# Alternating seven-product and plain pairs throughout, with the weights' low parts made from negated high parts and an accumulating DMA

## The chip, the cores and the metric

The kernel runs on one core of one Trainium2 chip. The metric is the device time of one execution in microseconds; less is better. The core has a matrix engine (TensorE, PE in the profile, with its weight loads as PEld), a vector engine (VectorE, DVE), an activation engine (ScalarE, ACT), GpSimd (POOL), and SyncE (SP), which here only issues DMAs. Matrix products are summed in PSUM banks; all other tiles lie in SBUF.

## The reference

Two batches of 512 rows with 5120 features go through the same first layer of 256 units; the results are joined and go through three small layers:

```python
out1 = white_features @ w_in.T + b_in
out2 = black_features @ w_in.T + b_in
x = _clipped_relu(jnp.concatenate([out1, out2], axis=1))
x = _clipped_relu(x @ w_h1.T + b_h1)
x = _clipped_relu(x @ w_h2.T + b_h2)
return x @ w_out.T + b_out
```

All is float32. The first layer is nearly all of the work: 5120 features, 256 units, 1024 columns of batch.

## The kernel before

**Layout.** The host lays `features` out as 5120 rows of 1280 columns: 256 of weights (W), 512 of the white batch, 512 of the black one. 256 rows are a *pair*: two tiles (t = 0, 1) of 128 rows, side by side in one SBUF buffer of 128 x 2560. There are 20 pairs. `raw` has four buffers for loaded pairs, `hi` and `lo` have six *slots* each.

**Three products for one.** To keep precision, each number is split in a high part, its value rounded to the type float32r (`hi`, made by a copy on ScalarE, `high_part`, L213), and a low part, the number less its high part (`lo`, a subtraction on VectorE, `low_part`, L265). TensorE then sums hi x hi, hi x lo and lo x hi.

**Two kinds of pairs.** `KINDS` (L27) names them. A plain pair ("P") multiplies the two weight halves of each tile with both batch sides: 4 products of 128 x 128 by 128 x 512 for each tile, three times for the parts, so 24 matmuls (`tile`, L389; L386 is their line). A seven-product pair ("S", after Strassen's scheme) takes the 2 x 2 blocks that the two tiles, the two weight halves and the two sides make, and computes 7 products of sums of blocks in place of 8: 21 matmuls (`strassen_pair`, L420; line L425). Its sums `sums` are made by VectorE (L315 to L326), rounded by ScalarE (L250, L252), and their low part is made by VectorE (L338). An S pair takes two slots, one for the plain blocks and one for the sums; a P pair takes one. `part_slots` gives the slots in turn, `slots_free_at[p]` the number of pairs that TensorE must have finished (`pairs_used`) before pair p may write its slots.

**Order.** The order of each engine is written out by hand: all engines go through the pairs in ascending order and wait on semaphores. SyncE loads pair p into `raw[p % 4]` as soon as VectorE has made the low parts of pair p - 4 from it (L186 to L198). In a plain pair ScalarE makes two high parts, one for each tile, and VectorE from pair 6 on (`BY_TILE`) one low part over all 2560 columns (L295). In an S pair ScalarE makes the high part of the plain blocks, then waits for VectorE's sums; VectorE makes the sums, the low part of the plain blocks (two instructions, 128 and 1792 columns), and the low part of the sums. `first_s` = 4 and `last_s` = 18 are the first and the last S pair; pair 4 is loaded in two halves.

**The end.** Seven products accumulate in banks q1, q5, q6, q7 and in the four banks `x_acc`. After pair 18 VectorE joins them into `x_acc` (L339 to L365): a copy of q1 is added to bank 2 (`join`, L343), then v = q6 - q1 and u = q5 + v, join of bank 0, c21 = q7 - v, join of bank 3, c22 = u - q7, join of bank 1. TensorE adds the plain pair 19 (`final`, L500 to L510) bank by bank in the order 2, 0, 3, 1, each after its join. VectorE then clips each bank in two halves (L371), TensorE makes the products of the second layer from them (L517), and two tiny layers and the store follow.

## Time and profile before

| | us |
|---|---|
| median of 3 runs | 116.6 |
| lowest, highest | 115.96, 116.61 |
| the profiled execution | 116.23 |
| span of its trace, first to last instruction | 114.4 |

The profile is that of one execution. All times in it count from the start of the span; the span leaves out 1.83 us of the profiled execution's own time. Busy time is the time in which an engine has an instruction of computing in work; waits, branches and the issue of a DMA don't count. In a timeline consecutive instructions of one kind are merged into a row (xcount), and a row's duration runs from its first start to its last end. A note in brackets names idle time ahead of it and what ended it.

### The profile page before, as it was taken

How to read it: one execution, taken by the hardware profiler on the slowest of the kernel's cores; microseconds unless marked ns; L12 is line 12 of the kernel's file. 1: busy time of each engine (PE TensorE's matmuls, PEld its weight loads, DVE VectorE, ACT ScalarE, POOL GpSimd, SP SyncE). 2: the span in 40 equal slices, each digit the busy share in tenths (PEclk: the TensorE clock that was granted, in tenths of full speed). 3: DMA queues.
4: the chain of work that ended last, by engine and by line, in shares of the span. 5: the costliest groups of instructions: out<-in, count | busy, mean ns of one | idle time of the engine just before them, and what ended most of it. 6: DMA issues, size and time to landing. Idle time of an engine off the chain costs nothing.

```text
span 114.4 us, 1343 instructions
## 1 busy us (share of the span) xinstructions
PE 110.5 (97%) x531; PEld 91.4 (80%) x531; DVE 103.2 (90%) x101; ACT 64.2 (56%) x64; POOL 0.2 (0%) x4
## 2 busy tenths in 40 slices
PE   7899999999999999999999999999999999999981
PEld 7888888888888888888888888888888888888850
DVE  0468899999999999999999999999999999998962
ACT  4449874599904996079509931991399059131000
POOL 0000000000000000000000000000000000000000
PEclk9999999999999999999999999999999999999999
DMA  3999999999699684895938576775860000000000
GB/s 67 422 399 406 424 421 433 415 437 422 276 319 412 233 333 124 365 419 168 390 103 358 154 304 179 288 229 229 265 241 0 0 0 0 0 0 6 0 0 1
DMA packets 4342, 26.44 MB, mean 231 GB/s; under 512 B 748, under 2 KB 1008, under 8 KB 2416
## 3 DMA queue, kind: packets, MB, share of 16 engines
q1 hardware_dynamic: 4192, 26.22, 59.6%
q10 hardware_dynamic: 144, 0.13, 0.4%
q8 instruction: 4, 0.07, 0.2%
q14 instruction: 2, 0.02, 0.0%
HBM read 26.35 MB, written 0.00 MB: 230 GB/s over the span
## 4 chain that ended last, share of the span: by engine, by line
PE 93%; DMA 3%; DVE 1%; issue 0%; ACT 0%
PE x_acc L386 62%; PE q L425 17%; PE x_acc L425 12%; DMA raw<-features 3%; PE q L517 1%; PE q L529 0%; ACT hi L214 0%; PE q L532 0%; DVE y L377 0%; DVE h_act L373 0%; DVE h_act L375 0%
## 5 line engine op out<-in xcount | busy, mean ns | idle before, releaser
L266 DVE TENSOR_TENSOR lo<-raw,hi 128x2560 fp32r<-128x2560 f32 (+6 forms) x38 | 53.3, 1434 | 2.3 <-ACT hi L214 2.0
L214 ACT ACTIVATE hi<-raw 128x1280 fp32r<-128x1280 f32 (+5 forms) x45 | 43.9, 1032 | 6.1 <-DMA raw<-features 5.9
L386 PE MATMUL x_acc<-lo,hi 128*128 128x512 f32 x104 | 32.7, 389 | 0.0
L386 PE MATMUL x_acc<-hi 128*128 128x512 f32 (+1 forms) x106 | 28.9, 389 | 0.3 <-ACT hi L214 0.3
L386 PE MATMUL x_acc<-hi,lo 128*128 128x512 f32 x104 | 29.1, 389 | 0.0
L250 ACT ACTIVATE hi<-sums 128x1280 fp32r<-128x1280 f32 x7 | 8.9, 1276 | 26.7 <-DVE sums L322 26.7
L386 PEld LDWEIGHTS x_acc<-hi 128*128 128x128 f32 x106 | 20.0, 192 | 4.5 <-DVE hi L270 0.5
L386 PEld LDWEIGHTS x_acc<-lo,hi 128*128 128x128 f32 x104 | 19.5, 188 | 4.1
L386 PEld LDWEIGHTS x_acc<-hi,lo 128*128 128x128 f32 x104 | 19.4, 188 | 4.0
L338 DVE TENSOR_TENSOR lo<-sums,hi 128x2560 fp32r<-128x2560 f32 x7 | 19.7, 2819 | 0.2 <-ACT hi L252 0.2
L425 PE MATMUL q<-hi,lo 128*128 128x512 f32 x28 | 8.9, 389 | 0.0
L425 PE MATMUL q<-lo,hi 128*128 128x512 f32 x28 | 8.9, 389 | 0.0
L252 ACT ACTIVATE hi<-sums 128x1280 fp32r<-128x1280 f32 x7 | 8.8, 1259 | 0.0
L425 PE MATMUL q<-hi 128*128 128x512 f32 x28 | 8.6, 389 | 0.0
L318 DVE TENSOR_TENSOR sums<-raw 128x1024 f32<-128x1024 f32 x6 | 7.3, 1218 | 0.0
L425 PE MATMUL x_acc<-lo,hi 128*128 128x512 f32 x21 | 7.2, 389 | 0.0
L425 PE MATMUL x_acc<-hi,lo 128*128 128x512 f32 x21 | 7.2, 389 | 0.0
L425 PE MATMUL x_acc<-hi 128*128 128x512 f32 x21 | 7.0, 389 | 0.0
L425 PEld LDWEIGHTS q<-lo,hi 128*128 128x128 f32 x28 | 5.3, 188 | 1.1
L425 PEld LDWEIGHTS q<-hi,lo 128*128 128x128 f32 x28 | 5.3, 188 | 1.1
L425 PEld LDWEIGHTS q<-hi 128*128 128x128 f32 x28 | 5.3, 188 | 1.1
L322 DVE TENSOR_TENSOR sums<-sums,raw 128x640 f32<-128x640 f32 x7 | 5.8, 825 | 0.2
(36 smaller groups left out, 47.8 us busy)
## 6 DMA issues: line engine op xcount, KB each, us to landing
raw<-features SPq DMA_DIRECT2D x15, 1280.0 KB, 5.5
raw<-features SPq DMA_DIRECT2D x9, 640.0 KB, 9.7
raw<-features SPq DMA_DIRECT2D x2, 256.0 KB, 3.6
par<-params SPq DMA_DIRECT2D x1, 131.0 KB, 5.5
raw<-features ACTq DMA_DIRECT2D x1, 128.0 KB, 3.3
h_bias<-bias_rows SPq DMA_DIRECT2D x2, 0.5 KB
y_bias<-bias_rows SPq DMA_DIRECT2D x1, 0.0 KB
out<-y SPq DMA_DIRECT2D x1, 2.0 KB
```

The source lines that it names most:

```text
L214: act.activation(hi[s][:, cols], raw[r][:, cols], ACT.Copy).then_inc(signal, 1)
L250: act.activation(hi[summed][:, 0:D2.stop], sums[:, 0:D2.stop], ACT.Copy).then_inc(sums_hi, 1)
L252: act.activation(hi[summed][:, D2.stop:D4.stop], sums[:, D2.stop:D4.stop], ACT.Copy).then_inc(sums_hi, 1)
L266: dve.tensor_tensor(lo[s][:, cols], raw[r][:, cols], hi[s][:, cols].bitcast(F32), ALU.subtract).then_inc(signal, n)
L318: dve.tensor_tensor(by_half[:, :, D1], b11_b22, b12_twice, ALU.add).then_inc(sums_made, 1)
L322: dve.tensor_tensor(sums[:, SB.start:D2.stop], sums[:, SC.start:D1.stop], x[:, A22.start:B22.stop], ALU.add).then_inc(sums_made, 1)
L338: dve.tensor_tensor(lo[summed][:, :], sums[:, :], hi[summed][:, :].bitcast(F32), ALU.subtract).then_inc(sums_lo, 1)
L386: return pe.matmul(x_acc[b][:, cols], w_part[s][:, at(t, slice(half * P, (half + 1) * P))], x_part[s][:, at(t, x_cols)], start=start, stop ...
L425: return pe.matmul(bank[:, :], w_part[w_slot][:, w], x_part[x_slot][:, x], start=start, stop=stop, skip_group_check=True)
L517: last = pe.matmul(h1_acc[j * units:(j + 1) * units, 0:P], par[:, b * units:(b + 1) * units], x_act[:, b, j * quarter:(j + 1) * quarter], ...
```

## The change

`KINDS` becomes P P P P S P S P ... S P: after pair 3 seven-product pairs and plain ones take turns. The eight plain pairs after pair 4 (5, 7, ... 19) are in the new list `by_dma`. For them:

- VectorE makes low parts of the 2048 feature columns alone, not of the 512 weight columns.
- ScalarE writes the negated high part of the weights into the weight columns of the `lo` slot (`negated_weights`), within the S pair ahead. In pair 4 it does so behind the copies of the sums, in all others in front of them. It waits there for the load of pair p+1 and for its slot.
- GpSimd, which did nothing but set four constants before, then issues a DMA that reads the weights of that pair from DRAM once more, 256 KB, and adds them to what stands in `lo`. The weights less their high part are the low part.
- TensorE's order in such a pair (`features_pair`): for each tile four hi x hi and four hi x lo products, then a wait for that DMA (`weights_lo`), and the eight products of the low weights last. Pair 19 waits for it as well.

```diff
-KINDS = "PPPPSPPSPPSPSPSPSPSP"
+KINDS = "PPPPSPSPSPSPSPSPSPSP"
...
+    by_dma = [p for p in range(first_s, pairs) if KINDS[p] == "P"]
+
+    def landings(p):
+        return 16 * (by_dma.index(p) // 2 + 1)
...
+            def negated_weights(p):
+                s, r = part_slots[p][0], p % RAW_SLOTS
+                act.wait_ge(pair_loaded[r], loads(p))
+                if slots_free_at[p]:
+                    act.wait_ge(pairs_used, slots_free_at[p])
+                act.activation(weights(lo[s]), weights(raw[r]), ACT.Copy, scale=-1.0).then_inc(weights_negated, 1)
...
-                if slots_free_at[p]:
+                if slots_free_at[p] and p not in by_dma:
                     act.wait_ge(pairs_used, slots_free_at[p])
...
+                    if p != first_s:
+                        negated_weights(p + 1)
                     act.wait_ge(sums_made, made + 3)
                     act.activation(hi[summed][:, 0:D2.stop], sums[:, 0:D2.stop], ACT.Copy).then_inc(sums_hi, 1)
                     act.wait_ge(sums_made, made + 5)
                     act.activation(hi[summed][:, D2.stop:D4.stop], sums[:, D2.stop:D4.stop], ACT.Copy).then_inc(sums_hi, 1)
+                    if p == first_s:
+                        negated_weights(p + 1)
...
-                            low_part(part_slots[p][0], r, at(t, ALL), lo_ready)
+                            low_part(part_slots[p][0], r, at(t, FEATURES if p in by_dma else ALL), lo_ready)
...
-                        low_part(part_slots[p][0], r, slice(0, pair_width), lo_ready, TC)
+                        s = part_slots[p][0]
+                        dve.tensor_tensor(features_of(lo[s]), features_of(raw[r]), features_of(hi[s]).bitcast(F32),
+                                          ALU.subtract).then_inc(lo_ready, TC)
...
+        @block.gpsimd
+        def _(pool):
+            for n, p in enumerate(by_dma):
+                pool.wait_ge(weights_negated, n + 1)
+                pool.dma_start(weights(lo[part_slots[p][0]]),
+                               pair_dram[p].rearrange("p (t n) -> p t n", t=TC)[:, :, W].bitcast(F32R),
+                               accum_op=ALU.add).then_inc(weights_lo[n % 2], 16)
...
+            def features_pair(p):
+                for t in range(TC):
+                    pe.wait_ge(hi_ready, tiles_split(p, t))
+                    for b in WHITE_BLOCKS + BLACK_BLOCKS:
+                        product(b, hi, hi, p, t)
+                    pe.wait_ge(lo_ready, tiles_split(p, t))
+                    for b in WHITE_BLOCKS + BLACK_BLOCKS:
+                        product(b, hi, lo, p, t)
+                pe.wait_ge(weights_lo[by_dma.index(p) % 2], landings(p))
+                for t in range(TC):
+                    for b in WHITE_BLOCKS + BLACK_BLOCKS:
+                        last = product(b, lo, hi, p, t, stop=(p == last_s - 1 and t == TC - 1 and b == 1))
+                return last
...
                 if n == 0:
                     pe.wait_ge(lo_ready, tiles_split(final, TC - 1))
+                    pe.wait_ge(weights_lo[by_dma.index(final) % 2], landings(final))
```

How the instructions stand in a row on ScalarE, from the copies of pair 4's sums to those of the next seven-product pair, before (pair 5 in slot 0 from raw1, pair 6 in slot 1 from raw2, then the plain blocks of pair 7):

```order
L250 ACTIVATE hi5<-sums 128x1280
L252 ACTIVATE hi5<-sums 128x1280
L214 ACTIVATE hi0<-raw1 128x1280 x2
L214 ACTIVATE hi1<-raw2 128x1280 x2
L214 ACTIVATE hi2<-raw3 128x128
L214 ACTIVATE hi2<-raw3 128x1792
L250 ACTIVATE hi3<-sums 128x1280
L252 ACTIVATE hi3<-sums 128x1280
```

and after (L240 is the negation, L233 the high part, L279 and L281 the copies of the sums):

```order
L279 ACTIVATE hi5<-sums 128x1280
L281 ACTIVATE hi5<-sums 128x1280
L240 ACTIVATE lo0<-raw1 128x2x256
L233 ACTIVATE hi0<-raw1 128x1280 x2
L233 ACTIVATE hi1<-raw2 128x128
L233 ACTIVATE hi1<-raw2 128x1792
L240 ACTIVATE lo3<-raw3 128x2x256
L279 ACTIVATE hi2<-sums 128x1280
L281 ACTIVATE hi2<-sums 128x1280
```

Pair 6 is now the seven-product pair, and the negation for pair 7 (slot 3, raw3) stands in front of the copies of pair 6's sums.

VectorE before, from the low part of the sums of pair 18 through the plain pair 19 into the joins:

```order
L338 TENSOR_TENSOR lo1<-sums,hi1 128x2560
L266 TENSOR_TENSOR lo2<-raw3,hi2 128x2560
L344 SCALAR_TENSOR_TENSOR x_acc2<-q1_copy,par,x_acc2 128x512
L353 TENSOR_TENSOR sums<-q6,q1_copy 128x512
L356 TENSOR_TENSOR sums<-q5,sums 128x512
```

and after (L371 is the low part of the sums, L327 that of the features alone):

```order
L371 TENSOR_TENSOR lo2<-sums,hi2 128x2560
L327 TENSOR_TENSOR lo3<-raw3,hi3 128x2x1024
L377 SCALAR_TENSOR_TENSOR x_acc2<-q1_copy,par,x_acc2 128x512
L386 TENSOR_TENSOR sums<-q6,q1_copy 128x512
L389 TENSOR_TENSOR sums<-q5,sums 128x512
```

Nothing has changed places there; the plain pair's one instruction is two pieces of 1024 columns.

## Rows read from the trace of the kernel before

**Rows 1.** The page: busy us and share of each engine; granted clock in tenths

```profile
PE 110.5 (97%) x531; PEld 91.4 (80%) x531; DVE 103.2 (90%) x101; ACT 64.2 (56%) x64; POOL 0.2 (0%) x4
...
PEclk9999999999999999999999999999999999999999
```

**Rows 2.** Chain that ended last, by time: start us, us, what

```profile
31.96 10.88 PE x_acc L386 x48
...
93.84 5.44 PE x_acc L386 x24
...
104.04 5.44 PE x_acc L386 x24
109.48 1.28 PE q L517 x32
```

**Rows 3.** Timeline of VectorE: start us, us, line, op, tile; pairs 5 to 12

```profile
27.78 5.62 DVE L266 TENSOR_TENSOR lo<-raw,hi 128x1280 fp32r<-128x1280 f32 x3
33.32 0.42 DVE L315 TENSOR_TENSOR sums<-raw 128x256 f32<-128x256 f32 x1
...
46.93 0.42 DVE L315 TENSOR_TENSOR sums<-raw 128x256 f32<-128x256 f32 x1
...
55.06 2.82 DVE L266 TENSOR_TENSOR lo<-raw,hi 128x2560 fp32r<-128x2560 f32 x1
57.79 0.42 DVE L315 TENSOR_TENSOR sums<-raw 128x256 f32<-128x256 f32 x1
```

**Rows 4.** Groups of VectorE by form: count, busy us, mean ns, idle before

```profile
L266 DVE TENSOR_TENSOR lo<-raw,hi 128x2560 fp32r<-128x2560 f32 x8 | 22.5, 2819 | 0.0
...
L266 DVE TENSOR_TENSOR lo<-raw,hi 128x1280 fp32r<-128x1280 f32 x7 | 10.3, 1489 | 0.7 <-ACT hi L214 0.4
...
L318 DVE TENSOR_TENSOR sums<-raw 128x1024 f32<-128x1024 f32 x6 | 7.3, 1218 | 0.0
```

**Rows 5.** Timeline of VectorE at the end, from pair 19's low part

```profile
98.53 2.82 DVE L266 TENSOR_TENSOR lo<-raw,hi 128x2560 fp32r<-128x2560 f32 x1
101.42 0.76 DVE L344 SCALAR_TENSOR_TENSOR x_acc<-q_copy,par,x_acc 128x512 f32<-128x512 f32 x1
102.33 0.69 DVE L353 TENSOR_TENSOR sums<-q,q_copy 128x512 f32<-128x512 f32 x1 [0.16 <-PE q L425]
103.13 0.69 DVE L356 TENSOR_TENSOR sums<-q,sums 128x512 f32<-128x512 f32 x1
104.08 0.75 DVE L344 SCALAR_TENSOR_TENSOR x_acc<-sums,par,x_acc 128x512 f32<-128x512 f32 x1 [0.26 <-PE x_acc L425]
...
106.84 0.76 DVE L344 SCALAR_TENSOR_TENSOR x_acc<-sums,par,x_acc 128x512 f32<-128x512 f32 x1
107.51 2.77 DVE L371 TENSOR_SCALAR x_act<-x_acc 128x256 f32<-128x256 f32 x8
```

**Rows 6.** ScalarE: timeline of two stretches, and one group by form

```profile
24.84 6.75 ACT L214 ACTIVATE hi<-raw 128x1280 fp32r<-128x1280 f32 x6
...
49.37 1.27 ACT L250 ACTIVATE hi<-sums 128x1280 fp32r<-128x1280 f32 x1 [4.53 <-DVE sums L322]
50.55 1.26 ACT L252 ACTIVATE hi<-sums 128x1280 fp32r<-128x1280 f32 x1
51.72 4.21 ACT L214 ACTIVATE hi<-raw 128x1280 fp32r<-128x1280 f32 x4
...
L214 ACT ACTIVATE hi<-raw 128x512 fp32r<-128x512 f32 x5 | 3.1, 619 | 0.0
```

**Rows 7.** DMA issues: KB each, median us to landing; one group's issue in ns

```profile
raw<-features SPq DMA_DIRECT2D x15, 1280.0 KB, 5.5
raw<-features SPq DMA_DIRECT2D x9, 640.0 KB, 9.7
raw<-features SPq DMA_DIRECT2D x2, 256.0 KB, 3.6
...
L181 SPq DMA_DIRECT2D raw<-features x2: 403/418/433, 0.7 to 1.2; - x2
```

More of the change, by code:

```diff
@@ L58, in build @@
     SIDES = (WHITE, BLACK)
+    FEATURES = slice(hidden, width)
     WHITE_0 = slice(hidden, hidden + batch // 2)
@@ L89, in tiles_split @@
         return TC * KINDS[EARLY:p].count("P") + t + 1
+    by_dma = [p for p in range(first_s, pairs) if KINDS[p] == "P"]
+    def landings(p):
+        return 16 * (by_dma.index(p) // 2 + 1)
     assert not slots_free_at[first_s]
+    for p, q in zip(by_dma, by_dma[2:]):
+        assert slots_free_at[q] > p
     def loads(p):
@@ L136, in build @@
         pair_loaded = [sem(f"pair_loaded{s}") for s in range(RAW_SLOTS)]
+        weights_negated = sem("weights_negated")
+        weights_lo = [sem(f"weights_lo{n}") for n in range(2)]
         params_loaded = sem("params_loaded")
@@ L172, in build, with features_of, weights @@
         block = ctx.enter_context(nc.Block())
+        def features_of(tensor):
+            return tensor[:, :].rearrange("p (t n) -> p t n", t=TC)[:, :, FEATURES]
+        def weights(tensor):
+            return tensor[:, :].rearrange("p (t n) -> p t n", t=TC)[:, :, W]
         def at(t, cols):
@@ L387, in product, with tile @@
                                  x_part[s][:, at(t, x_cols)], start=start, stop=stop, skip_group_check=True)
-            def tile(p, t, stop=False):
+            def features_pair(p):
[11 more added lines that the diff above has]
+                return last
+            def tile(p, t):
                 pe.wait_ge(hi_ready, tiles_split(p, t))
@@ L396, in tile @@
                 for b in WHITE_BLOCKS + BLACK_BLOCKS:
-                    product(b, lo, hi, p, t, stop=(stop and b == 1))
+                    product(b, lo, hi, p, t)
                 for b in BLACK_BLOCKS:
@@ L492, in _ @@
             for p in range(EARLY, final):
-                if KINDS[p] == "P":
+                if p in by_dma:
+                    features_pair(p).then_inc(pairs_used, 1)
+                elif KINDS[p] == "P":
                     tile(p, 0)
-                    tile(p, 1, stop=(p == last_s - 1)).then_inc(pairs_used, 1)
+                    tile(p, 1).then_inc(pairs_used, 1)
                 else:
```

## The prediction

> **What bounds the kernel now.** The page's busy shares come first: TensorE 97% and VectorE 90% of the span, ScalarE 56%, at a granted clock of full speed throughout (2.4 GHz, the upper of its two levels) [rows 1]. Then the chain that ended last, in order of time: from 31.96 us on it is TensorE alone, without a gap. A plain pair takes 24 matmuls and 5.44 us, so one matmul costs 5.44/24 = 0.2267 us; pair 18, of the seven-product kind, starts at 93.84 + 5.44 = 99.28 and ends at 104.04, so 21 matmuls take 4.76 us [rows 2]. By that view alone TensorE is the bound and everything else is hidden.
>
> The VectorE timeline says how thin that cover is. VectorE has no idle time between 27.78 and 101.3. A seven-product pair occupies it from its first sum to the next plain pair, 46.93 to 55.06 = 8.13 us, and a plain pair of one instruction from 55.06 to 57.79 = 2.73 us [rows 3]. (The busy time of that instruction is 2.819 us [rows 4]; consecutive instructions overlap by 0.09 us, so I count from start to start.) A turn of one seven-product and one plain pair is 10.86 us on VectorE and 5.44 + 4.76 = 10.20 us on TensorE. VectorE loses 0.66 us in each such turn and lives on the lead from the early plain pairs. After pair 19's low part it still has eight steps of the end to do and then clips: it waits for TensorE 0.16 and 0.26 us, starts the eight clipping instructions (L371) at 107.51 and runs them in one piece of 2.77 us, to 110.28 [rows 5]. The first-layer products of TensorE start at 109.48 [rows 2], but the last of them needs the last clip. So in the last 7 us both engines arrive together, and a later VectorE shows in the end one for one.
>
> **The change part by part.**
>
> *One more seven-product pair.* Before there are seven such pairs (4, 7, 10, 12, 14, 16, 18), after it eight (4, 6, 8, ... 18). TensorE saves 24 - 21 = 3 matmuls, 3 x 0.2267 = 0.68 us. VectorE gains one pair of 8.13 and loses one of 2.73: +5.40 us.
>
> *Weights left out of VectorE's low parts.* All eight plain pairs after pair 4 (5, 7, ... 19) subtract 2048 columns in place of 2560. The rows give 2.819 us for 2560 and 1.489 for 1280 columns [rows 4], so 1.330/1280 = 1.039 ns for one column, and 512 columns less are 0.53 us less: 8 x 0.53 = 4.26 us saved. The one instruction now has two pieces of 1024 columns. By the slope it takes 2.29 us busy, 2.20 us from start to start. If it cost as much as two instructions of 1024 columns, each would take 1.13 from start to start (27.78 to 33.32 are 5.54 us; less the 2.73 of pair 6 and halved, 1.40 for 1280 columns; less 0.27 for 256 of them, 1.13), in all 0.07 us more on each of seven pairs, 0.5 us. Nothing in the rows would make it faster than the slope. I take the slope, since a two-piece sum of 1024 columns (L318) takes 1.218 us [rows 4] and the slope gives 1.489 - 0.266 = 1.223.
>
> *Sum on VectorE:* +5.40 - 4.26 = +1.14 us. Against the trace: the sums' low part of pair 4 ends at 27.78 as before. Pair 5 in two instructions takes 2.27, to 30.05. A turn is then 8.13 + 2.20 = 10.33 us. Pair 18 starts on VectorE at 30.05 + 6 x 10.33 = 92.0, its low parts are there at 100.2, and pair 19's are done at 102.4 (before: 98.53 + 2.73 = 101.26).
>
> *Does TensorE stall before that?* It starts pair 6 at 31.96 + 5.44 = 37.40 and pair 18 at 37.40 + 6 x 10.20 = 98.6, 0.68 us earlier than before. It needs a pair's low parts of the sums 11 matmuls in: pair 6 at 39.9 (VectorE ready at 38.2), pair 18 at 101.1 (ready at 100.2). The lead shrinks from 1.7 to 0.9 us and does not run out. So TensorE's 0.68 us arrive at the end of pair 18, at 103.36 instead of 104.04.
>
> *Where it goes.* VectorE's end chain begins when pair 19's low part is done, 102.4, and now finds all that it waited for: pair 18's plain part ended at 100.0 and ScalarE's copy 0.6 later. In the order of [rows 5], from start to start and without the two waits: join of bank 2 at 102.4, v sum 103.1, u sum 103.9, join 0 at 104.6. From join 0 to join 1 it is 106.84 - 104.08 = 2.76 us and to the clips 3.43, so join 1 stands at 107.4 and the clips run from 108.05 (before: 107.51). TensorE, free at 103.36, does bank 2 to 104.7, waits for join 0 until 105.4, and ends bank 1 at 109.7; the clips of bank 1 are reached by VectorE only at 108.05 + 6 x 0.346 = 110.1, so VectorE stays the later one. The eight clips end at 110.8 instead of 110.28, and what follows is unchanged: **+0.55 us**. (Of the +1.14, some 0.6 is taken up by waits that VectorE had at the end.)
>
> *ScalarE.* Each negation copies 512 columns: 0.62 us by the row of that size [rows 6], 8 x 0.62 = 5.0 us. It stands in front of the copies of the sums, before which ScalarE idled 4.53 us in a turn [rows 6]: hidden. Behind it in the queue are those copies, for which TensorE and VectorE wait, so the two waits that it brings count: that pair p+1 is loaded, and that pair p-3 is used. ScalarE comes to it 1.9 us before VectorE begins pair p's sums (51.72 + 4.21 = 55.93 against 57.79). VectorE frees the raw buffer of p+1 a turn, 10.3 us, before those sums, and a load lands 5.5 us after its issue [rows 7], so it is there 4.8 us before them. TensorE begins pair p 7.35 us after VectorE does (37.40 against 30.05) and has ended pair p-3 10.20 before that, so 2.9 us before the sums. Both waits are over when ScalarE arrives, the second by 1 us only. If the cover of 4.5 us were gone, 0.6 us in each turn would delay the sums.
>
> *The accumulating DMA.* No row shows one, nor a DMA issued by GpSimd. 256 KB are added to SBUF, eight times, issued by an engine that issues none before. For pair 5 the negation begins where ScalarE began that pair's high parts, 24.84 [rows 6], and ends at 25.5; TensorE needs the result 16 matmuls into the pair, 31.96 + 3.63 = 35.6. That is 10.1 us of cover. Later it is 13 to 17: ScalarE has negated 1.3 us before VectorE starts pair p's sums, and TensorE needs the result 7.35 + 4.76 + 3.63 us after that start, pair 19's at about 103.8 against 90.7. The nearest rows are 3.6 us to landing for 256 KB, and 9.7 us for the 640 KB loads that queue at the start [rows 7]. Cost at the one end 0; at the other, were it three times as late as the 3.6 us, under 1 us, once, at pair 5. I take 0, by the row of its size. The 2 MB more (8 x 256 KB) are 8% of the 25.6 MB that the loads bring in by [rows 7].
>
> Here the Trainium skill speaks to a step that the trace cannot. "DMA: Bandwidth & Descriptors", section on the anatomy of one DMA on the GpSimd path, fits 2.0 us plus the bytes over 436 GB/s; by that an estimate for 256 KB is 2.6 us. "Collectives: The Full Stack", on why a reduction runs at half the rate, says that the add needs two source reads. Doubled, the estimate is 3.2 us. No run here shows it yet; the sum stays at zero by either.
>
> *GpSimd's own work.* It has to issue the eight DMAs while VectorE runs at its limit. If that costs VectorE nothing, 0. If VectorE stood still for as long as the longest kind of issue of SyncE's queue, 0.43 us [rows 7], for each of eight, 3.4 us, and all of it would reach the end. I take 0, as the subtraction of 2560 columns takes 2.82 us at 55.06, with loads under way, and at 98.53 [rows 3, 5], but this is the weakest step.
>
> The skill's "SBUF — State Buffer", section on port contention, states that a VectorE instruction with two SBUF inputs contends with a GpSimd instruction that reads SBUF and not with one that only writes it. Nearly all of VectorE's work here has two SBUF inputs. By that rule the cost is zero if descriptors are only written, and of the size of the second rival below if they also read; no row of before can tell.
>
> *Time.* The profiled execution took 116.23 us for a span of 114.4. With 0.55 more it would take 116.8. The median of the runs is 116.6, so the median after should be 117.1, +0.5%. A measurement of this kernel can tell about 1% from no change.
>
> **Rivals.**
>
> 1. *TensorE sets the pace to the end: 115.9 us.* The chain speaks for it: TensorE alone over 95 us, and 3 matmuls fewer. It needs VectorE to be 1.2 us earlier than I sum, which no row gives. 10%.
>
> 2. *Slower: the eight DMAs of GpSimd hold VectorE up, 118.8 us.* Place: VectorE's low parts and sums from 25 to 100 us. Price: half of the 0.43 us for each, 1.7 us, on top of 117.1. It passes 1% from 0.08 us per DMA on, as the end follows VectorE one for one. At the full price 120.5. For it: nothing else on VectorE has any slack. Against: steady VectorE rows beside other DMA work. 20%.
>
> 3. *The accumulated weights come late: 118.0 us.* Two streams are read and the addition is done on the way. From 10.1 us on TensorE waits in pair 5, and since it has no slack in its own row it keeps the delay: at 12 us it ends pair 18 at 105.3, which is 1.2 us later than before, and the rest follows, 0.9 us above my sum. For it: the loads of the start are queued for 9.7 us. Against: at 25 us that queue is over. 6%.
>
> 4. *ScalarE stands in front of the negation with the copies of the sums behind it: 118.1 us.* VectorE needs those copies 5.3 us after it begins a pair's sums and has them at 4.9, so the negation may start as late as 1.8 us after that beginning. A load would have to take 12.5 us from its issue for that; 1 us in all beyond it gives the time. 4%.
>
> **How the numbers follow.** My forecast has 60%. From the bounds: 0.5 us for the form of the subtraction, and about 0.4 us for the spread of the runs (115.96 to 116.61), give its own range of 116.5 to 117.8. The first rival takes the lower end to 116.0, the second the upper to 118.8; outside remain the full price of rival 2 and the worst of 3. Faster by over 1% (below 115.4) would need more than the 0.68 us that TensorE can save: 4%. Slower by over 1% (above 117.8): most of rivals 2 to 4 and a little of the forecast, 26%. Within 1%: 70%.
>
> **What would show it.** Right: TensorE without a gap from pair 6 to pair 18, which ends near 103.4; a VectorE turn of 10.33 us; subtractions of 2 x 1024 columns at 2.29 us; pair 19's low part done at 102.4; a wait of TensorE of 0.7 us for VectorE's join of bank 0; clips from about 108.05; landings of GpSimd's DMAs well under 10 us; span 114.9. Wrong: VectorE instructions of unchanged size that last longer near GpSimd's issues (rival 2), TensorE waiting for the lo tiles from a DMA (3), idle time of ScalarE ahead of the negation put down to a load or to TensorE (4), or clips from 107.0 or earlier (1).

## The result and the profile after

The changed kernel takes 116.94 us (median of 12 runs) against 116.11 us of the kernel before (12 runs). The ratio is 1.0069, with a 95% interval of 1.0050 to 1.0088: slower by 0.8 us, 0.6 to 1.0. The forecast was 117.1 us, or 0.55 us above the profiled execution. (Ratios here and below compare executions on the same chip, and leave out those more than 1.5% above the fastest of their own kernel.) The profiled execution took 116.96 us for a span of 115.1; before it was 116.23 for 114.4. So about 1.8 us lie outside the span in both, and GpSimd's DMA queue adds nothing there.

The page of the changed kernel: span, busy time of the engines, and DMA queues.

```profile
span 115.1 us, 1365 instructions
...
PE 110.4 (96%) x528; PEld 90.0 (78%) x528; DVE 104.0 (90%) x108; ACT 70.1 (61%) x74; POOL 9.0 (8%) x12
...
q1 hardware_dynamic: 4192, 26.22, 62.2%
q0 software_dynamic: 2176, 2.10, 11.9%
```

Three matmuls fewer on TensorE, and hardly less busy time. A new queue, q0, brings GpSimd's 2.10 MB.

The end of the chain that ended last, in order of time (start us, us, what), answers to [rows 2]:

```profile
98.28 0.23 PE q L480
...
99.67 0.61 ACT q_copy L286
...
100.40 0.92 DVE lo L327
...
102.60 0.75 DVE x_acc L377
...
104.84 0.77 DVE x_acc L377
105.60 0.04 issue
105.64 4.45 PE x_acc L427 x18
110.09 1.39 PE q L575 x32
```

Before, this chain was TensorE alone from 31.96 to the small layers at the end (110.77). Now it leaves TensorE within pair 18 and runs over VectorE: pair 19's low part (L327), the joins (L377), and only then TensorE's last 18 matmuls. (The chain enters VectorE over ScalarE's copy of q1, L286, which ends at 100.28. That copy held nobody up: VectorE was busy without a gap until it began L327 at 100.40, and the first join, which needs the copy, comes at 102.60.)

VectorE's timeline, which answers to [rows 3, 5]: the start of pair 5, one turn (pairs 10 and 11), and the end.

```profile
28.00 2.35 DVE L297 TENSOR_TENSOR lo<-raw,hi 128x1024 fp32r<-128x1024 f32 x2
30.27 0.42 DVE L348 TENSOR_TENSOR sums<-raw 128x256 f32<-128x256 f32 x1
...
50.94 0.41 DVE L348 TENSOR_TENSOR sums<-raw 128x256 f32<-128x256 f32 x1
...
59.06 2.28 DVE L327 TENSOR_TENSOR lo<-raw,hi 128x2048 fp32r<-128x2048 f32 x1
61.27 0.42 DVE L348 TENSOR_TENSOR sums<-raw 128x256 f32<-128x256 f32 x1
...
100.40 2.28 DVE L327 TENSOR_TENSOR lo<-raw,hi 128x2048 fp32r<-128x2048 f32 x1
102.60 0.75 DVE L377 SCALAR_TENSOR_TENSOR x_acc<-q_copy,par,x_acc 128x512 f32<-128x512 f32 x1
...
104.84 0.75 DVE L377 SCALAR_TENSOR_TENSOR x_acc<-sums,par,x_acc 128x512 f32<-128x512 f32 x1
...
108.26 2.73 DVE L404 TENSOR_SCALAR x_act<-x_acc 128x256 f32<-128x256 f32 x8
```

Two things are to be seen. A turn, 50.94 to 61.27, is 10.33 us, where TensorE takes 10.20. And no row from pair 19's low part to the clips carries an idle note any more: VectorE does not wait for TensorE there, TensorE waits for VectorE. In TensorE's timeline that wait reads:

```profile
103.49 0.69 PE L427 MATMUL x_acc<-hi 128*128 128x512 f32 x2 [0.38 <-DVE x_acc L377]
...
105.64 0.73 PE L427 MATMUL x_acc<-hi 128*128 128x512 f32 x2 [0.56 <-DVE x_acc L377]
```

The DMA issues by line (KB each, median us to landing), against [rows 7]:

```profile
raw<-features SPq DMA_DIRECT2D x15, 1280.0 KB, 7.8
...
lo<-features POOLq DMA_DIRECT2D x8, 256.0 KB, 8.5
```

The accumulating DMAs land late, and the loads went from 5.5 to 7.8 us. None of it is in the chain, whose only DMA is the first load, as before.

### The profile page after: what moved, and what is told of

It is laid out like the page before. It is cut to its first block, busy times and chain, and to the rows that moved or that the text cites. A ratio compares the mean times of both kernels' runs of the same rounds, so it can differ in the third digit from the quotient of the medians.

```text
span 115.1 us, 1365 instructions
## 1 busy us (share of the span) xinstructions
PE 110.4 (96%) x528; PEld 90.0 (78%) x528; DVE 104.0 (90%) x108; ACT 70.1 (61%) x74; POOL 9.0 (8%) x12
## 3 DMA queue, kind: packets, MB, share of 16 engines
q0 software_dynamic: 2176, 2.10, 11.9%
## 4 chain that ended last, share of the span: by engine, by line
PE 88%; DVE 4%; DMA 3%; issue 2%; ACT 1%; DVEq 0%
PE x_acc L427 56%; PE q L480 17%; PE x_acc L480 13%; DMA raw<-features 3%; DVE x_acc L377 1%; PE q L575 1%; DVE lo L327 1%; DVE sums L389 1%; ACT q_copy L286 1%; DVE sums L386 1%; PE q L587 0%; ACT hi L233 0%; PE q L590 0%; DVE y L410 0%; DVE h_act L408 0%
## 5 line engine op out<-in xcount | busy, mean ns | idle before, releaser
L233 ACT ACTIVATE hi<-raw 128x1280 fp32r<-128x1280 f32 (+5 forms) x45 | 43.2, 1020 | 5.3 <-DMA raw<-features 5.3
L297 DVE TENSOR_TENSOR lo<-raw,hi 128x128 fp32r<-128x128 f32 (+6 forms) x32 | 32.6, 1053 | 2.6 <-ACT hi L233 2.3
L427 PE MATMUL x_acc<-lo,hi 128*128 128x512 f32 x96 | 28.0, 390 | 0.0
L427 PE MATMUL x_acc<-hi 128*128 128x512 f32 (+1 forms) x98 | 26.6, 388 | 1.1 <-DVE x_acc L377 0.9
L427 PE MATMUL x_acc<-hi,lo 128*128 128x512 f32 x96 | 25.9, 390 | 0.0
L279 ACT ACTIVATE hi<-sums 128x1280 fp32r<-128x1280 f32 x8 | 10.2, 1276 | 22.9 <-DVE sums L355 22.9
L371 DVE TENSOR_TENSOR lo<-sums,hi 128x2560 fp32r<-128x2560 f32 x8 | 22.5, 2818 | 0.2 <-ACT hi L281 0.2
L427 PEld LDWEIGHTS x_acc<-hi 128*128 128x128 f32 x98 | 17.9, 188 | 5.8 <-DVE x_acc L377 1.1
L427 PEld LDWEIGHTS x_acc<-lo,hi 128*128 128x128 f32 x96 | 17.9, 188 | 3.9 <-DVE lo L297 0.2
L327 DVE TENSOR_TENSOR lo<-raw,hi 128x2048 fp32r<-128x2048 f32 x7 | 16.0, 2282 | 0.0
L417 POOL DMA_DIRECT2D lo<-features x8 | 8.8, 1104 | 83.6 <-ACT lo L240 83.6
L281 ACT ACTIVATE hi<-sums 128x1280 fp32r<-128x1280 f32 x8 | 10.1, 1258 | 0.0
L480 PE MATMUL x_acc<-lo,hi 128*128 128x512 f32 x24 | 8.2, 390 | 0.0
L480 PE MATMUL x_acc<-hi,lo 128*128 128x512 f32 x24 | 8.2, 389 | 0.0
```

The costliest lines, as they stand in the source:

```text
L233: act.activation(hi[s][:, cols], raw[r][:, cols], ACT.Copy).then_inc(signal, 1)
L279: act.activation(hi[summed][:, 0:D2.stop], sums[:, 0:D2.stop], ACT.Copy).then_inc(sums_hi, 1)
L281: act.activation(hi[summed][:, D2.stop:D4.stop], sums[:, D2.stop:D4.stop], ACT.Copy).then_inc(sums_hi, 1)
L297: dve.tensor_tensor(lo[s][:, cols], raw[r][:, cols], hi[s][:, cols].bitcast(F32), ALU.subtract).then_inc(signal, n)
L327: dve.tensor_tensor(features_of(lo[s]), features_of(raw[r]), features_of(hi[s]).bitcast(F32), ALU.subtract).then_inc(lo_ready, TC)
L371: dve.tensor_tensor(lo[summed][:, :], sums[:, :], hi[summed][:, :].bitcast(F32), ALU.subtract).then_inc(sums_lo, 1)
```

## The experiments

The theory: VectorE has more work than TensorE in a turn, its lead is used up at pair 18, and from pair 19's low part on the end follows VectorE one for one; the DMAs and the negation are hidden. The rivals: GpSimd's DMAs take time from VectorE or hold up the loads; ScalarE's longer queue delays the sums; TensorE's count of matmuls decides.

### Eight seven-product pairs without the offload

```diff
-    by_dma = [p for p in range(first_s, pairs) if KINDS[p] == "P"]
+    by_dma = []
```

(all plain pairs take the code path of the kernel before on every engine, without `negated_weights` and without a wait for `weights_lo`)

> The order of pairs of the changed kernel (eight seven-product pairs), but VectorE subtracts all 2560 columns of every plain pair, with no negation and no accumulating DMA. My theory, that VectorE's total work sets the end: VectorE has 5.40 us more to do than before (8.13 - 2.73), of which about 0.6 is taken up by its waits at the end; +4.8 us, 120.9. Pair 19's low part ends near 106.7 in the trace and TensorE waits for lo of the sums in the last pairs. Rival, that TensorE's count of matmuls decides: 0.7 us less than before, 115.4.

It took 121.55 us (median of 4 executions) against 116.34 of before; the ratio is 1.0442 (1.0392 to 1.0491), 5.1 us slower, 4.6 to 5.7. The rival is out, and the 4.8 us expected lie inside the interval. VectorE's timeline in it:

```profile
28.77 2.89 DVE L297 TENSOR_TENSOR lo<-raw,hi 128x1280 fp32r<-128x1280 f32 x2
...
107.64 0.75 DVE L380 SCALAR_TENSOR_TENSOR x_acc<-q_copy,par,x_acc 128x512 f32<-128x512 f32 x1
```

From pair 5's low part to the first join are 78.87 us. Before they were 101.26 - 27.78 = 73.48 [rows 3, 5], and 73.48 + 5.40 = 78.88: the term is right to the hundredth. In this one execution VectorE came to pair 5 0.99 us later than before, since loads of the start landed later, and the clips begin at 113.30 in place of 107.51: 5.79 us, of which 4.80 are left without the late start. And the list of waits shows TensorE waiting in the pairs themselves:

```profile
PEld q L483 <- DVE lo L374: 5.1, 7, 0.8
```

### The offload without the eighth pair

```diff
-KINDS = "PPPPSPSPSPSPSPSPSPSP"
+KINDS = "PPPPSPPSPPSPSPSPSPSP"
...
+    by_dma = [p for p in range(first_s, pairs) if KINDS[p] == "P" and KINDS[p - 1] == "S"]
```

> The old order of pairs (seven seven-product pairs), but the seven plain pairs that follow one of them (5, 8, 11, 13, 15, 17, 19) get their weights' low part from negation and DMA; the plain pairs 6 and 9 stay with VectorE alone. VectorE has 7 x 0.53 = 3.7 us less to do than before. My theory: no change, 116.1 +- 0.3, because TensorE's end of pair 18 (104.04) opens the join of bank 0, and the joins and clips from there on (6.2 us) are the same chain as before. Rival, that VectorE's work as a whole was already the bound of the kernel before: 0.5 us or more faster.

116.39 us against 116.34, ratio 1.0012 (0.9986 to 1.0038): no difference, as the theory has it. VectorE at the end:

```profile
95.72 2.29 DVE L328 TENSOR_TENSOR lo<-raw,hi 128x2048 fp32r<-128x2048 f32 x1
101.04 0.75 DVE L380 SCALAR_TENSOR_TENSOR x_acc<-q_copy,par,x_acc 128x512 f32<-128x512 f32 x1 [3.04 <-ACT q_copy L286]
...
103.70 0.75 DVE L380 SCALAR_TENSOR_TENSOR x_acc<-sums,par,x_acc 128x512 f32<-128x512 f32 x1 [0.26 <-PE x_acc L483]
```

3.04 us of VectorE's time are idle ahead of the joins in this trace, and still the join of bank 0 stands at TensorE's end of pair 18. What VectorE saves is worth nothing while TensorE opens the joins.

The list of waits shows one thing more: in this kernel the wait in front of the negation is real.

```profile
ACT lo L240 <- PE x_acc L430: 11.0, 4, 3.0
```

The four stand in the alternating part (pairs 13, 15, 17, 19); one of 2.8 us for pair 11 comes on top. The first of the four in ScalarE's timeline, with the copies behind it:

```profile
58.20 0.63 ACT L240 ACTIVATE lo<-raw 128x512 fp32r<-128x512 f32 x1 [2.95 <-PE x_acc L430]
59.03 1.28 ACT L279 ACTIVATE hi<-sums 128x1280 fp32r<-128x1280 f32 x1 [0.20 <-DVE sums L358]
```

VectorE and ScalarE are further ahead of TensorE here, so ScalarE comes to the negation before TensorE has finished with the slot. Ahead of the copies only 0.20 to 0.74 us of idle time are left, where the changed kernel has 3.26. It is still hidden, but the faster VectorE is, the thinner this cover gets.

### The changed kernel without pair 19's low part

The low part of pair 19's features is left out, and with it TensorE's wait; TensorE multiplies what pair 15 left there.

```diff
-                    else:
+                    elif p != final:
                         dve.wait_ge(hi_ready, tiles_split(p, TC - 1))
...
-                    pe.wait_ge(lo_ready, tiles_split(final, TC - 1))
```

> The changed kernel, but VectorE makes no low part of pair 19's features (TensorE multiplies what pair 15 left in that slot); GpSimd's DMA and all else stay. It takes 2.2 us off VectorE just ahead of the joins. My theory: VectorE's lateness at the end is the whole loss, so now TensorE's end of pair 18, 0.68 us earlier than before, opens the joins: 0.65 us faster than before, 115.45, and 1.4 to 1.5 us faster than the changed kernel. Rival, that GpSimd's DMAs or the waits for them cost the time: it stays at or above the time of before, 116.1 to 116.9.

115.59 us against 116.34; ratio 0.9957 (0.9920 to 0.9993), 0.5 us faster than before (0.1 to 0.9), with all eight DMAs in place. The join of bank 0 stands at 103.25, and its idle note is back:

```profile
103.25 0.75 DVE L377 SCALAR_TENSOR_TENSOR x_acc<-sums,par,x_acc 128x512 f32<-128x512 f32 x1 [0.28 <-PE x_acc L480]
```

2.2 us less on VectorE just ahead of the joins turn the loss into a gain of the size of TensorE's three matmuls (0.68 us; the interval does not tell 0.5 from it).

### The changed kernel without the DMAs

GpSimd counts the semaphore up as soon as the weights are negated; the addition to the weights' low part is left out.

```diff
-                pool.dma_start(weights(lo[part_slots[p][0]]),
-                               pair_dram[p].rearrange("p (t n) -> p t n", t=TC)[:, :, W].bitcast(F32R),
-                               accum_op=ALU.add).then_inc(weights_lo[n % 2], 16)
+                pool.sem_inc(weights_lo[n % 2], 16)
```

> The changed kernel with GpSimd adding to the semaphore at once in place of issuing the eight accumulating DMAs; the addition to the weights' low part is left out. My theory: the DMAs cost nothing on the path, so the time is that of the changed kernel, 116.9 +- 0.3, while the loads land again in 5.5 us in place of 7.8. Rival, that GpSimd's descriptor work or the slower loads cost some of the 0.8 us: 116.1 to 116.5, and VectorE's pair 19 low part ends before 102.4.

117.01 us, ratio to before 1.0065 (1.0027 to 1.0102), the same as with the DMAs. Loads land in 5.6 us again. VectorE in it:

```profile
27.64 2.35 DVE L297 TENSOR_TENSOR lo<-raw,hi 128x1024 fp32r<-128x1024 f32 x2
...
102.24 0.75 DVE L377 SCALAR_TENSOR_TENSOR x_acc<-q_copy,par,x_acc 128x512 f32<-128x512 f32 x1
```

102.24 - 27.64 = 74.60 us, and with the DMAs 102.60 - 28.00 = 74.60. The rival put the mark at an absolute time (102.4), and 102.24 is before it; but the whole difference lies ahead of pair 5, where neither kernel has issued such a DMA. Over the stretch in which the DMAs run they cost VectorE nothing.

### Twice as many DMAs, and the changed kernel again

The first has one accumulating DMA for each tile, 16 of 128 KB; the second is the changed kernel as it is.

```diff
+                for t in range(TC):
+                    pool.dma_start(lo[part_slots[p][0]][:, at(t, W)], pair_dram[p, :, at(t, W)].bitcast(F32R),
+                                   accum_op=ALU.add).then_inc(weights_lo[n % 2], 16)
```

> The changed kernel with sixteen accumulating DMAs of 128 KB, one for each tile, in place of eight of 256 KB: GpSimd's issuing work about doubled. Theory: it costs VectorE nothing, as the kernel without these DMAs had the same VectorE times; its low parts of the sums stay at 2818 ns and the time at the changed kernel's, within 0.3 us. Rival, that GpSimd's issues take something from VectorE: 2818 ns rises, and the time by 0.1 us or more for each further DMA, 0.8 us or more in all.

> The changed kernel once more, beside the two above and the kernel before on the same chip. Theory: 0.55 us by the sum, 0.83 us by the first measurement; the ratio to before should be 1.005 to 1.007. If it comes below 1.003, the part of the first result above the sum was chance; if it repeats 1.007, VectorE's start of pair 5 or its time from there to the joins has to show a further 0.2 us against the kernel before.

The ratios to before were 1.0099 (1.0036 to 1.0162) for the sixteen and 1.0122 (1.0069 to 1.0176) for the changed kernel. They don't differ from each other, and the second is compatible with the first measurement, 1.0069, at the edge. But 1.0122 is above the 1.005 to 1.007 expected, and the single times show why it says too much. The six executions of the changed kernel fall in two groups, 116.76 to 117.03 and 118.18 to 118.29 us; of the kernel before nine lie at 115.69 to 116.59 and two at 117.56 and 117.74. The two late ones of before are left out of the ratio, the three late ones of the changed kernel are in it. Group against group the ratio of medians is 1.006 for the early and 1.005 for the late executions, 0.6 to 0.7 us. GpSimd's busy time for a turn's issues rose from 1.09 to 1.76 us, and VectorE's low part of the sums stayed:

```profile
L371 DVE TENSOR_TENSOR lo<-sums,hi 128x2560 fp32r<-128x2560 f32 x8 | 22.6, 2819 | 0.2 <-ACT hi L281 0.2
```

From pair 5 to the first join are 27.72 to 102.33, 74.61 us, where eight DMAs gave 74.60. The rival on VectorE is out.

The trace of the changed kernel again, a span of 116.5 us, shows where 1.3 us more can come from. ScalarE's timeline at the start:

```profile
3.91 1.26 ACT L233 ACTIVATE hi<-raw 128x256 fp32r<-128x256 f32 x3 [1.49 <-DMA raw<-features]
8.52 1.36 ACT L233 ACTIVATE hi<-raw 128x768 fp32r<-128x768 f32 x2 [3.35 <-DMA raw<-features]
```

and VectorE's start of pair 5 and of the joins:

```profile
29.30 2.35 DVE L297 TENSOR_TENSOR lo<-raw,hi 128x1024 fp32r<-128x1024 f32 x2
...
103.91 0.75 DVE L377 SCALAR_TENSOR_TENSOR x_acc<-q_copy,par,x_acc 128x512 f32<-128x512 f32 x1
```

ScalarE could start on the second tile at 8.52 only, where it had been 6.39 in the first trace (3.35 us of idle time in place of 0.93), VectorE reached pair 5 at 29.30, and 74.61 us later the joins. The expectation asked for a further 0.2 us on VectorE; what there is lies ahead of pair 5 (28.00 in the first trace, 27.78 in that of before), and it varies from one execution to the next with the first loads.

How often an execution starts late was not asked by any run. Of the kernel before 7 of 78 executions here took over 117.4 us, of the changed kernel 4 of 18 took over 118, and of the two versions with white features of pairs 17 and 19 by DMA, below, 10 of 21 were late ones. If the change makes late starts more frequent, it costs more on average than the ratios say; that stays open.

### The negation behind the copies

```diff
-                    if p != first_s:
-                        negated_weights(p + 1)
                     act.wait_ge(sums_made, made + 3)
...
-                    if p == first_s:
-                        negated_weights(p + 1)
+                    negated_weights(p + 1)
```

> The changed kernel, with every negation behind the copies of the sums (as in pair 4) in place of in front of them. Theory: both places are covered. ScalarE's high parts of pair p+1 come 0.5 us later, 7.7 us after pair p's sums begin, and VectorE wants them at 8.1: time as the changed kernel's, within 0.3 us, and no idle time of VectorE after 30 us. Rival, that the negation in front of the copies delays them and costs part of the 0.8 us: 0.3 us or more less than the changed kernel.

The ratio to before is 1.0095 (1.0032 to 1.0158), no different from the changed kernel beside it (1.0122). VectorE takes 103.99 - 29.39 = 74.60 us from pair 5 to the joins: the place of the negation costs it nothing, in front or behind. The interval is too wide to show 0.3 us by itself; the rows say that the rival on ScalarE is out.

The profiled execution, at 118.68 us, began late as the one above did, and shows one thing that no other did. Pair 5's negation stands behind the copies in the changed kernel too, so the edit does not touch it, but here its DMA took 11.0 us to land, and TensorE waited for it:

```profile
38.44 2.11 PE L424 MATMUL x_acc<-hi,lo 128*128 128x512 f32 x8 [1.16 <-DMA lo<-features]
```

From there on TensorE is late, and its end of pair 18 opens the join of bank 0 in place of VectorE; the time less VectorE's start of pair 5, 118.68 - 29.39 = 89.29 us, is 0.3 us longer than the 88.98 of the changed kernel's late execution. That is the third rival, in one execution, at the one pair where the cover was thin.

### White features by DMA too

The white half of the features of pair 19, then of pairs 17 and 19, goes the way of the weights: negated by ScalarE, completed by GpSimd's DMA. TensorE's products with them stand behind the wait for that DMA.

(`WIDE = (19,)` for pair 19 alone.)

```diff
+    WIDE = (17, 19)
+
+    def added(p):
+        return W_WHITE if p in WIDE else W
...
-                act.activation(weights(lo[s]), weights(raw[r]), ACT.Copy, scale=-1.0).then_inc(weights_negated, 1)
+                act.activation(by_tile_part(lo[s], added(p)), by_tile_part(raw[r], added(p)), ACT.Copy, scale=-1.0).then_inc(weights_negated, 1)
...
+                        cols = slice(added(p).stop, width)
+                        dve.tensor_tensor(by_tile_part(lo[s], cols), by_tile_part(raw[r], cols), by_tile_part(hi[s], cols).bitcast(F32),
```

> The changed kernel, with the white half of pair 19's features added to the weights that are negated by ScalarE and completed by GpSimd's DMA (768 columns of each tile, 768 KB), so VectorE subtracts 1024 columns there in place of 2048. Theory (the end follows VectorE one for one): 1024 x 1.039 ns = 1.06 us off VectorE ahead of the joins, join of bank 0 about 1.06 us earlier, time 1.0 to 1.1 us less than the changed kernel, 0.2 to 0.3 us less than before (about 115.9 where before is 116.1). Rival: the larger DMA (issued at about 93, needed at 103.8) lands later than 11 us after its issue, and TensorE waits for it; then the time stays at that of the changed kernel or above.

> The same for pairs 17 and 19: 2.1 us off VectorE. Theory: the gain stops where TensorE's end of pair 18 opens the join of bank 0, so not 2.1 but 1.4 us less than the changed kernel, 0.65 us less than before (115.45 where before is 116.1), as in the kernel without pair 19's low part; VectorE then waits again for TensorE before the joins. Rival, that VectorE goes on deciding: 2 us less than the changed kernel, 114.9; or that the larger DMAs hold the loads up and give the gain back.

Pair 19 alone: 115.91 us against 116.13, ratio 0.9992 (0.9959 to 1.0024). From pair 5 to the first join VectorE now takes 101.33 - 27.79 = 73.54 us, 1.06 less than 74.60, and the end followed it: the span is 113.9 where it was 115.1 (0.21 of that from the start); by the ratios it is 0.9 us less than the changed kernel, with 1.0 to 1.1 expected. Its one DMA of 768 KB landed in 6.9 us. Against before it is no measurable gain.

Pairs 17 and 19: ratio 0.9955 (0.9910 to 1.0000), the same as without pair 19's low part. It stands on a minority, though: of nine executions four took 115.13 to 115.37 us and five, late ones, 116.46 to 117.36, so the median of all nine, 116.46, is no better than the 116.13 of before. VectorE at the end:

```profile
99.33 1.22 DVE L330 TENSOR_TENSOR lo<-raw,hi 128x1024 fp32r<-128x1024 f32 x1
100.56 0.76 DVE L380 SCALAR_TENSOR_TENSOR x_acc<-q_copy,par,x_acc 128x512 f32<-128x512 f32 x1
...
103.22 0.76 DVE L380 SCALAR_TENSOR_TENSOR x_acc<-sums,par,x_acc 128x512 f32<-128x512 f32 x1 [0.26 <-PE x_acc L485]
```

The first 1.06 us pay in full, of the second only the part down to TensorE's end of pair 18. 2.1 us are saved on VectorE and 1.3 us gained in time (1.0069 to 0.9955): in between the bound changes hands.

### Fewer clips

```diff
+                parts = 2 if n == 3 else 1
```

(banks 2, 0 and 3 clipped by one instruction of 512 columns each)

> The same, and the clips of banks 2, 0 and 3 as one instruction of 512 columns each in place of two of 256. Theory: the chain from the join of bank 0 to the last clip is what ends last once TensorE sets its start; each merged clip saves some 0.07 us, so 0.15 to 0.2 us less than the kernel above, until TensorE's own end of bank 1 is the bound. Rival: later clips of the first halves delay TensorE's next products and nothing is gained.

Ratio to before 0.9945 (0.9912 to 0.9978), which does not differ from 0.9955. The gain did not come: VectorE's clips take 106.78 to 109.55 with three wide and two narrow instructions, 2.77 us as with eight (so in [rows 5]).

```profile
106.78 2.77 DVE L408 TENSOR_SCALAR x_act<-x_acc 128x512 f32<-128x512 f32 x5
```

TensorE ends pair 19 at 103.32 + 5.44 = 108.76, and the last two clips need that end. Both engines meet here, so shortening one of them gives nothing. Still, of the versions that leave nothing out this is the one whose interval lies wholly below the kernel before, by 0.2 to 0.9%. Five of its twelve executions were late ones (116.41 to 117.22 us); the median of all twelve is 115.62 against 116.13.

### Plain DMAs in place of accumulating ones

The DMAs write the weights over the negated values, so the low part of the weights is replaced by the weights themselves.

```diff
-                               accum_op=ALU.add).then_inc(weights_lo[n % 2], 16)
+                               ).then_inc(weights_lo[n % 2], 16)
```

> The changed kernel, but GpSimd's eight DMAs write the weights plainly in place of adding them (the low part of the weights is then the weights themselves). If the addition is what makes them land in 8.5 us beside loads, they land in 3 to 5 us here and the loads in under 6.5 us (7.8 with the addition); if it is the sharing of the queues with loads or the issue by GpSimd, both stay near 8. Time as the changed kernel's in either case.

The DMA rows of its page:

```profile
raw<-features SPq DMA_DIRECT2D x15, 1280.0 KB, 6.5
...
lo<-features POOLq DMA_DIRECT2D x8, 256.0 KB, 4.2
```

4.2 us for a plain one and 8.5 for an accumulating one of the same size, so the addition is about half of the landing time; the loads go from 5.5 (no such DMA) over 6.5 to 7.8 (the expectation had them under 6.5). The rival, that both stay near 8, is out. GpSimd's instruction is shorter too, 0.71 us in place of 1.09. This is one execution, a late one of 118.14 us: VectorE reached pair 5 at 29.14, and 118.14 - 29.14 = 89.00 us, as in the changed kernel (116.96 - 28.00 = 88.96).

## Why the prediction was right or wrong, step by step

**TensorE saves 0.68 us and delivers it at pair 18.** Right. It ends pair 18 about 1 us earlier in this trace (pair 18 begins at 98.28, before 99.28), 0.34 of it because pair 5 already began at 31.62. Where VectorE lets it through, about 0.5 us arrive in the measured time, by the kernels without pair 19's low part and with white features by DMA; the traces of the latter, below, show 0.70.

**VectorE has 1.14 us more to do.** Right, and the sharpest term: from pair 5's low part to the end of pair 19's, 73.48 us before and 102.60 - 28.00 = 74.60 after, +1.12. The subtraction of 2 x 1024 columns takes 2.28 us (forecast 2.29). Its two halves were shown apart: the eighth pair alone gives +5.39, so the offload takes back 4.27.

**The low parts come in time until pair 18.** Right, but closer than I had it: the lead of 0.9 us was about 0.3, as TensorE ran earlier and VectorE later than in the trace before, and once TensorE's weight load waits 0.18 us for the low part of the sums. In the kernel without pair 19's low part, where VectorE came to pair 5 at 28.11, it waits twice for it, 0.5 us in all. Another 0.1 us in a turn, 0.6 to 0.7 by pair 18, is by these numbers an estimate of what would have used the lead up and brought waits in the pairs, as in the kernel without the offload.

**At the end VectorE decides.** Right in kind and in the rows. Join of bank 0 to the clips is 3.42 us (3.43), and the wait of TensorE for that join is there: 0.56 us. I had it wait only there; it waits 0.38 us for the join of bank 2 as well. The clips end at 110.99, 0.71 us later than 110.28, where the sum said 0.55. 0.22 of the 0.71 is VectorE's later arrival at pair 5 (28.00 against 27.78), 0.49 is the rest. (The products at 109.48, which the prediction calls those of the first layer, are those of the second, L517; the argument is the same.)

**The size of the sum.** Forecast +0.55 us, measured +0.8 (0.6 to 1.0), just outside. The term that was mis-sized is the base, one execution of the kernel before. The traces show it when the time of each profiled execution is set against the moment at which the engine that bounds it began pair 5:

| kernel | time, us | pair 5 begins | difference |
|---|---|---|---|
| *VectorE opens the joins* | | on VectorE | |
| changed | 116.96 | 28.00 | 88.96 |
| changed, again | 118.28 | 29.30 | 88.98 |
| without the DMAs | 116.60 | 27.64 | 88.96 |
| sixteen DMAs | 116.67 | 27.72 | 88.95 |
| plain DMAs | 118.14 | 29.14 | 89.00 |
| white of 19 by DMA | 115.70 | 27.79 | 87.91 |
| without the offload | 121.95 | 28.77 | 93.18 |
| *TensorE opens the joins* | | on TensorE | |
| before | 116.23 | 31.80 | 84.43 |
| offload, seven S pairs | 115.87 | 31.42 | 84.45 |
| white of 17 and 19 by DMA | 115.35 | 31.62 | 83.73 |
| the same, fewer clips | 115.50 | 31.76 | 83.74 |

TensorE's starts here are those of its timeline, before and changed:

```profile
31.80 1.07 PE L386 MATMUL x_acc<-hi 128*128 128x512 f32 x4
```

```profile
31.45 1.07 PE L427 MATMUL x_acc<-hi 128*128 128x512 f32 x4
```

(The chain that ended last has the same moments at 31.96 and 31.62.) The first five rows, whose VectorE has the same work, agree to 0.05 us; 1.06 us less of it give 1.05. In the lower half before and the offload agree to 0.02, and the three matmuls are worth 0.70 us (forecast 0.68). (Two traces fit neither half, as TensorE waited within the pairs: without pair 19's low part, 84.01 by TensorE's start, and the negation behind the copies, 89.29 by VectorE's.) With the start of the trace of before, 27.78, the changed kernel takes 27.78 + 88.96 = 116.74, which is +0.51 us against 116.23: at equal starts the sum was right to 0.04. What it left out is that the kernel before hangs on TensorE's start and the changed kernel on VectorE's, and that the one trace of before had TensorE late (31.80; 31.37 to 31.76 in nine of the other twelve, 33.32 to 33.50 in three) and VectorE early (27.78; 27.64 to 28.11 in eight of the other twelve, 28.77 to 29.39 in four). From the medians, an estimate: 116.94 - 88.96 = 27.98 for the one and 116.11 - 84.43 = 31.68 for the other, which gives back the 0.8. That the usual start of the kernel before is 31.68 rests on this estimate, as there is only one trace of it.

The forecast of the time itself, 117.1 us, came within 0.2 of the 116.94 measured, and that is in part luck: its base, the median of three runs, 116.6, was 0.5 us above the 116.11 of twelve, and the increase was 0.3 us too small.

**ScalarE's negation is hidden.** Right: 0.61 us each, and 3.26 us of idle time left in a turn ahead of the copies of the sums. Its waits were over, as forecast; with the old order of pairs they are not (13.8 us in all for TensorE) and cost nothing either.

**The accumulating DMA.** The zero was right for the changed kernel, the duration wrong. I took 3.6 us to landing by the row of the same size, and it is 8.5 beside loads (4.4 for the last one, which has no load beside it). The step that failed is to price a DMA that adds by a plain one at a time when the queues are empty. The cover of 10.1 us at pair 5 shrank to 1.2 us to spare: issued at 26.0, landed in 8.0, needed at 31.62 + 3.63 = 35.2. One late execution of another kernel, with 11.0 us, used it up.

By the fit of the Trainium skill's "DMA: Bandwidth & Descriptors" (anatomy of one DMA on the GpSimd path) the estimate was 2.6 us; the plain DMAs beside loads measured 4.2. The Trainium skill's "Collectives: The Full Stack" (why ReduceScatter is half of AllGather) puts the halved rate of a reduction down to its two source reads. The landing times here, 8.5 against 4.2 us, stand in about that ratio, but that does not show the reason: with the same DMAs other kernels had medians of 6.6 to 8.8 us, and the queue's packets took 11.9% of the DMA engines' time against 8.5% for plain ones, 1.4 times. Both times are well above the estimates of 3.2 and 2.6 us, and the measurement decides.

**GpSimd's issues cost VectorE nothing.** Right, though I had called it the weakest step: 74.60 us without DMAs, 74.60 with eight, 74.61 with sixteen. An issue takes GpSimd 1.09 us, not the 0.43 with which I bounded it. The Trainium skill's "SBUF — State Buffer" (who interferes with whom) says that a VectorE instruction with two SBUF inputs contends with GpSimd's reads of SBUF and not with its writes. VectorE's low parts are of that kind and show no contention in these traces, so by that rule the issue does not read SBUF, or too little to be seen in 0.01 us.

**The rivals.** TensorE as the pace to the end (1) fails as the chain leaves it at pair 18. The DMAs holding VectorE up (2) is out by three kernels, a late landing (3) and a blocked ScalarE (4) by the list of waits, which names neither for the changed kernel (ahead of a negation ScalarE waited at most 0.9 us for a load in any of the others); the late landing was seen in one execution of another kernel.

## What to carry to other kernels

An engine at 90% can be the bound of a kernel whose other engine shows 97%: count both engines' time for one turn of the loop, from start to start, and multiply the difference by the number of turns against the lead that the early part built up. Where one engine opens the last stage and another closes it, a saving on the first is worth only what the second is ready to take; here 3 matmuls saved on TensorE needed more than the first 1.1 us off VectorE before they showed in full. And where two engines arrive together, a baseline of one trace is good to a few tenths of a microsecond only, as each may have started late for a reason of its own. Take the time from a common point in the kernel to its end, for each kernel by the engine that bounds it: here that agreed to 0.05 us between executions whose times differ by 1.7 us.

## What the runs showed of the hardware that was not expected

- An accumulating DMA of 256 KB from DRAM into SBUF, issued by GpSimd, landed 8.5 us after its issue beside loads of 1280 KB (median of the changed kernel; 6.6 to 8.8 in the other kernels with them, one landing of 11.0), a plain one 4.2 us; the last one, with no load beside it, took 4.4 us, and one of 768 KB 6.9 us.
- Such DMAs slowed the loads from 5.5 to 7.8 us to landing (7.3 to 8.4 in the other kernels), plain ones to 6.5 us, although they bring in only 8% more bytes.
- GpSimd was busy for 1.09 us with the issue of an accumulating DMA and for 0.71 us with that of a plain one; SyncE's issue of a load took 0.33 to 0.43 us. VectorE took the same 74.60 us for its work beside none, eight or sixteen of GpSimd's issues.
- The first loads of an execution can land about 2 us later than in others (ScalarE's second tile at 8.52 us against 6.39), and the whole kernel is then about 1.3 us longer.
